# A tower of embedding, causal attention and routed MLP on one core: the values of two chunks taken together in every second step, the second norm in halves, the MLP from step 1

## The chip, the cores and the metric

One core of a Trainium2 chip runs the whole program. The metric is device time in microseconds (us) of one execution, lower is better. A comparison of two kernels is by the ratio of their times.

## The reference

For 8 batches of 2048 tokens with 64 features (all in float32):

```python
h = table[ids][:, 192:256]                      # gathered rows
x = layernorm(h)
q = concat(x@Wq@Wqc, rope(x@Wq@Wqr)); k = the same with Wkv, Wkc, Wkr; v = x@Wkv@Wv
h = h + softmax(causal(q k^T / 8)) v            # one head, T = 2048, per batch
y = layernorm(h)
a = relu(y @ Wi.T + bi)
for l in 0, 1:                                  # groups of 256 tokens share one routed expert
    a = relu(a@Ws[l] + bs[l] + a@Wr[l, expert].T + br[l, expert] + a)
out = h + a @ Wo.T + bo
```

## The kernel before

The outer loop has an iteration `b` for each batch, one more ahead of the first (-1) and one behind the last (8). In iteration `b` the attention of batch `b` is computed, the first norm, the projections and the row maxima of batch `b+1` are prepared, and the second norm and the MLP of batch `b-1` are finished. An iteration has `NS` = 20 steps `s`. Each step is one chunk of the causal score matrix: two blocks of 128 keys against (at most) 512 queries. There are 4 query blocks; block `i` takes 2i full chunks and 2 chunks at the diagonal (512 + 384 and 128 + 256 useful columns), so the chunks 0, 1, 4, 5, 10, 11, 18, 19 are diagonal ones.

The order of every engine's work is written out by hand, step by step, and all engines run the same steps in order:

- TensorE (PE): `scores` of chunk `s` into the PSUM pair `S[s % 2]` (L721, L722, two passes for each key block), after the exponential of chunk `s-2` has read that pair; then what is due at point 0 of the step; then `values` of chunk `s - LAG` (`LAG` = 2) into `Y` (L740); then what is due at point 1. The scores have 128 output columns of weights. The values use 64, one key block on each half of the array's columns, so the two halves of a chunk run side by side.
- The pieces: 40 matmuls for each batch (`piece`, L795) that VectorE reduces to row maxima (`reduce_piece`, L1036 and L1039). Of the pieces of a step the first half are "borrowed": they are written into the pair `S[(s + 1) % 2]` and so wait until the exponential of chunk `s-1` has read it. The others use the bank `M`. The next step's scores wait until the borrowed pieces are reduced.
- T events (one bank `T`, used in order): transposes of the normalised rows (`xT`), projection (`proj`, L766), transposes of q and k (`qkT`, L771), of the maxima (`mT`, L774). F events (one bank `F`, used in order): output projection of the attention (`attn`, L815), then for each of 4 token blocks `x2T` (L823), `in` (L826, L827), `mlp0`, `mlp1` (L837), `out` (L842). Tables (`T_STEADY`, `F_EVENTS`) give the step and point of each.
- ScalarE (ACT): the exponential of each chunk (L634), copies of `T`, `F` and `Y`, the relus (L621), squares for both norms (L681, L690), the high part of the second norm's result (L684).
- VectorE (DVE): the maxima, sums for the norms (`sums`, L955, L958, L960), the low parts, residual additions. In iteration 1, steps 0 to 6, it also adds the shared expert's weights to the 16 routed ones (`mlp_weights`, L943, L947).
- GpSimd (POOL): gathers (L493), centring (L507), the power -0.5 of the variance (L513, L502), normalising (L519), zeroing above the diagonal (`cut`, L540), rope (L577 to L581), residual with bias (L531).
- The DMA queue of SyncE issues the copies of q and k, the maxima's row (`mrow`), the expert weights and the outputs, in step order too.

```python
F_EVENTS = sorted(
    [(h // 2, h % 2, "attn", i) for i, h in enumerate((8, 16, 2, 4))]
    + [(min(h + 2 * j, 2 * NS - 1) // 2, min(h + 2 * j, 2 * NS - 1) % 2, k, c) for c, h in enumerate((19, 22, 29, 32))
       for j, k in enumerate(("x2T", "in", "mlp0", "mlp1", "out")) if (j, c) != (0, 0)]
    + [(10, 0, "x2T", 0)])
```

So the MLP runs in steps 10 to 19, and the T events in steps 4 to 16 with `mT` at (12, 1), (16, 0) and, in the next iteration, (2, 0), (9, 1).

## Time and profile before

| | |
|---|---|
| time, median of 3 executions (lowest to highest) | 649.95 us (648.85 to 651.0) |
| the profiled execution: time, and span from first to last instruction | 650.13 us, 648.4 us |
| busy share of the span: PE, DVE, ACT, POOL | 92%, 56%, 51%, 49% |
| granted TensorE clock, mean | 0.997 |
| scores of step 0, first start, iterations 0 to 7 | 41.2, 115.6, 192.9, 266.2, 340.2, 413.5, 487.3, 560.6 us |

The kernel has an opening (0 to 41 us), eight iterations of which those of batches 2 to 6 are alike, and a tail (from 623.3 us, the scores of the last chunk). A difference of two neighbouring starts is the length of an iteration. The busy times of PE overlap at the ends of its matmuls, since their ends are modelled; the distance from one start to the next says how long a matmul holds the engine.

### The profile page before, as it was taken

The page shows a single profiled execution, that of the slowest core. Times are in us where ns is not written, and L with a number is a line of the kernel's source. Part 1 is how long each engine was busy: PE and PEld are TensorE (multiplying, and loading weights), DVE is VectorE, ACT ScalarE, POOL GpSimd, SP SyncE. Part 2 cuts the span into 40 slices and gives each one's busy share as a digit, 9 for nine tenths or more (in the row PEclk, how much of TensorE's full clock was granted, in tenths as well). Part 3 has the DMA queues.
Part 4 walks back from the last instruction along what each step waited for, and adds up shares of the span by engine and source line. Part 5 has one row for each costly group of instructions (what it writes and reads, how often), then busy time and mean ns, then how long its engine had stood idle before and what let it go on. Part 6 is the DMA issues. An engine that isn't in the chain of part 4 may idle for free.

```text
span 648.4 us, 9306 instructions
## 1 busy us (share of the span) xinstructions
PE 595.5 (92%) x2926; PEld 376.3 (58%) x2926; DVE 360.8 (56%) x898; ACT 333.1 (51%) x537; POOL 318.3 (49%) x369
## 2 busy tenths in 40 slices
PE   0568889989999999999999999999999999999998
PEld 0344544555766566655666566655666566655566
DVE  4468746974456635674456635664367625477222
ACT  5123344345654565455655565455664465445555
POOL 5657573686436843576526843576524520143011
PEclk9999999989999999999999999999999999999999
DMA  6355754015521355106521345106530235100211
GB/s 86 65 110 135 157 99 105 6 24 127 140 59 17 78 135 122 21 11 139 138 61 16 76 105 144 30 10 141 128 73 9 63 84 139 42 17 18 81 34 49
DMA packets 52721, 50.16 MB, mean 77 GB/s; under 512 B 26114, under 2 KB 37186, under 8 KB 52674
## 3 DMA queue, kind: packets, MB, share of 16 engines
q1 hardware_dynamic: 48098, 44.59, 26.5%
q0 software_dynamic: 4096, 4.20, 7.6%
q10 hardware_dynamic: 480, 0.79, 0.5%
q8 instruction: 24, 0.39, 0.3%
q14 instruction: 23, 0.19, 0.1%
HBM read 7.47 MB, written 4.19 MB: 18 GB/s over the span
## 4 chain that ended last, share of the span: by engine, by line
PE 80%; DVE 7%; DMA 4%; issue 3%; DVEq 2%; ACT 2%; SPq 1%; POOL 1%; ACTq 0%
PE Y L740 19%; PE S L721 10%; PE S L722 9%; PE F L837 8%; PE M L795 7%; PE S L795 5%; PE T L766 4%; PE F L842 4%; PE F L815 4%; PE F L823 2%; PE T L771 2%; DMA Q<-QKl 2%; DVEq L956 1%; DMA G<-in_table,rows_all 1%; DVE pm L1039 1%
## 5 line engine op out<-in xcount | busy, mean ns | idle before, releaser
L634 ACT ACTIVATE prob<-S 128x1024 f32<-128x1024 f32 (+2 forms) x160 | 143.3, 896 | 155.8 <-PE S L722 153.2
L740 PE MATMUL Y<-prob,X 128*64 128x512 f32 (+3 forms) x640 | 158.7, 554 | 0.0
L493 POOL DMA_INDIRECT G<-in_table,rows_all x128 | 127.2, 993 | 33.0 <-issue 24.9
L721 PE MATMUL S<-Q,K 128*128 128x512 f32 (+1 forms) x320 | 129.2, 408 | 11.1 <-DVE pm L1036 4.5
L722 PE MATMUL S<-Q,K 128*128 128x512 f32 (+1 forms) x320 | 116.4, 368 | 0.0
L1039 DVE TENSOR_REDUCE pm<-M 128x1 f32<-128x512 f32 x93 | 64.1, 690 | 57.3 <-PE M L795 57.0
L1039 DVE TENSOR_REDUCE pm<-S 128x1 f32<-128x512 f32 x99 | 67.4, 688 | 46.2 <-PE S L795 46.0
L721 PEld LDWEIGHTS S<-Q,K 128*128 128x128 f32 x320 | 60.6, 190 | 36.4 <-issue 20.3
L795 PEld LDWEIGHTS M<-K,Q 128*128 128x128 f32 x146 | 27.5, 188 | 84.6 <-issue 37.9
L795 PE MATMUL M<-K,Q 128*128 128x512 f32 (+2 forms) x146 | 68.4, 469 | 1.1 <-DVE pm L1039 1.1
L621 ACT ACTIVATE hid<-F,wexp 128x256 f32<-128x256 f32 x112 | 47.0, 470 | 39.7 <-PE F L837 39.5
L795 PE MATMUL S<-K,Q 128*128 128x512 f32 (+2 forms) x174 | 62.9, 392 | 4.5 <-DMA Q<-QKl 4.5
L722 PEld LDWEIGHTS S<-Q,K 128*128 128x128 f32 x320 | 60.8, 190 | 8.5
L837 PE MATMUL F<-hid,wexp 128*128 128x256 f32 x224 | 59.0, 386 | 0.2
L1036 DVE CUSTOM_DVE_ANT_0 M<-M,edge_q 128x512 f32<-128x512 f32 (+3 forms) x53 | 31.8, 599 | 47.4 <-PE M L795 46.7
L540 POOL TENSOR_SCALAR_AFFINE_SELECT prob<-prob 128x256 f32<-128x256 f32 x64 | 27.1, 424 | 63.2 <-ACT prob L634 62.2
L577 POOL TENSOR_TENSOR rt<-QK,rope_sb 128x64 f32<-128x64 f32 x56 | 18.3, 349 | 78.6 <-ACT QK L647 78.3
L740 PEld LDWEIGHTS Y<-prob,X 128*64 128x64 f32 x640 | 32.2, 135 | 36.4 <-issue 30.8
L513 POOL TENSOR_TENSOR stat<-stat,lnc 128x16 f32<-128x16 f32 x13 | 38.6, 2966 | 26.4 <-DVE stat L960 26.3
L1036 DVE CUSTOM_DVE_ANT_0 S<-S,edge_q 128x128 f32<-128x128 f32 (+3 forms) x75 | 31.9, 426 | 25.5 <-PE S L795 25.2
L837 PEld LDWEIGHTS F<-hid,wexp 128*128 128x128 f32 x224 | 39.4, 189 | 9.8 <-ACT hid L621 4.1
L766 PE MATMUL T<-wqk,XT 128*128 128x256 f32 x124 | 34.9, 406 | 5.6 <-issue 4.5
(139 smaller groups left out, 812.3 us busy)
## 6 DMA issues: line engine op xcount, KB each, us to landing
K<-QKh SPq DMA_DIRECT2D x61, 128.0 KB, 2.4
Q<-QKh SPq DMA_DIRECT2D x61, 128.0 KB, 2.4
wexp<-experts SPq DMA_DIRECT2D x60, 129.0 KB, 2.0
K<-QKl SPq DMA_DIRECT2D x32, 128.0 KB, 2.4
Q<-QKl SPq DMA_DIRECT2D x32, 128.0 KB, 2.4
H<-G SPq DMA_DIRECT2D x8, 512.0 KB, 3.3
out<-O SPq DMA_DIRECT2D x32, 128.0 KB, 1.9
G<-in_table,rows_all POOLq DMA_INDIRECT x128, 3.7
```

The lines of the kernel that those rows point to most:

```text
L493: nc.gpsimd.indirect_dma_start(out=G[nb % 2][:, t, :], out_offset=None, in_=table_rows, in_offset=bass.IndirectOffsetOnAxis(ap=rows_all[:, ...
L513: return nc.gpsimd.tensor_tensor(st[:, 5, tiles], st[:, 4, tiles], lnc[:, 0:1].broadcast_to([P, tiles.stop - tiles.start]), ALU.pow)
L621: return nc.scalar.activation(dst, src, ACT.Relu, bias=bias)
L634: nc.scalar.activation(prob[s % PBUF][:, first:end], S[s % 2][:, first:end], ACT.Exp).then_inc(p_ready, 1)
L721: nc.tensor.matmul(dst, K1[par][:, ks], Q1[par][:, qs], start=True, stop=False)
L722: ins = nc.tensor.matmul(dst, K2[par][:, ks], Q2[par][:, qs], start=False, stop=True)
L740: ins = nc.tensor.matmul(Y[D * half:D * half + D, q0:q0 + w], X[par][:, part[0], :], prob[s % PBUF][:, col:col + w], start=first and not ( ...
L766: ins = nc.tensor.matmul(bank[:, 2 * P * j:2 * P * j + 2 * P], XT[:, P * j:P * j + P], wqk[:, :, :].rearrange("p a n -> p (a n)"), start=T ...
L795: nc.tensor.matmul(bank[:, 0:wide], Q1[q][:, P * t:P * t + P], K1[q][:, QB * g:QB * g + wide], start=True, stop=True).then_inc(m_full, 1)
L837: ins = nc.tensor.matmul(bank[:, cols], w[:, r, HID * layer:HID * layer + HID], h[:, cols], start=True, stop=True)
L1036: nc.vector.tensor_tensor_reduce(bank, bank, edge_q[:, QB - w:QB], 1.0, -KEEP, ALU.add, ALU.max, top).then_inc(m_free, 1)
L1039: nc.vector.tensor_reduce(top, bank, AX.X, ALU.max).then_inc(m_free, 1)
```

## The change

- Values: in iteration 0 as before. From iteration 1 on, an even step has none, and an odd step `s` has those of chunks `s-3` and `s-2`, one behind the other.
- A step now has three points: 0 (ahead of the values), 1 (right behind them), 2 (at the end). The events lie on slots, four for each pair of steps: the even step's point 0, and the three points of the odd step.
- Pieces: from step 10 on, one in each even step, always late and in `M`, and three in each odd step (two borrowed ahead of the values, one late).
- The MLP of a batch starts in step 1 of the next iteration and is spread over all 20 steps. For that the second norm is done in halves: tiles 0 to 7 in steps 10 to 19 of the batch's own iteration, tiles 8 to 15 in steps 3 to 11 of the next. The output projection of query block 2 moves from step 1 of the next iteration to step 15 of its own.
- Both norms take their statistics from `bn_stats` and `bn_aggr`, four tiles at a time, in place of two sums on VectorE and a square on ScalarE. On VectorE they stand behind the early pieces of an odd step or at the end of an even one, no longer ahead of a step's pieces.
- `mlp_weights` moves from steps 0 to 6 of iteration 1 to steps 12 to 17 of iteration 0.
- GpSimd's centring and power are done in halves (8 tiles) for both norms; its gathers are one or two in a step (`GATHER_AT`).

```diff
+def slot(h):
+    return h // 4 * 2 + (h % 4 > 0), max(h % 4 - 1, 0)
+TURNS_AT = {"xT": (6, 10, 18, 26), "proj": (8, 14, 22, 30), "qkT": (12, 17, 25, 33), "mT": (32, 2 * NS, 2 * NS + 4, 3 * NS)}
+T_STEADY = [(*slot(h), k, c) for k, at in TURNS_AT.items() for c, h in enumerate(at)]
+GATHER_AT = {1: 2, 2: 1, 3: 2, 5: 2, 6: 1, 8: 1, 9: 2, 10: 1, 11: 1, 12: 1, 13: 2}
+MAX_AT = {s: 3 if s % 2 else 1 for s in range(10, NS + 10)}
+MLP_AT = (1, 3, 5, 7, 11, 13, 15, 17, 21, 23, 24, 25, 27, 28, 31, 33, 35, 36, 37, 39)
+F_EVENTS = sorted([(*slot(h), "attn", i) for i, h in enumerate((9, 19, 29, 4))]
+                  + [(*slot(h), k, c) for h, (c, k) in zip(MLP_AT, ((c, k) for c in range(BLOCKS) for k in USES))])
+F_FIRST = [(4, 0, "attn", 0), (8, 0, "attn", 1), (14, 2, "attn", 2)]
...
+        def early(b, todo):
+            return (len(todo) + 1) // 2 if b <= 0 or len(todo) > 1 else 0
+        def spread_at(b, s):
+            found = [(b + 2, c) for at, c in ((17, 0), (18, 1), (19, 2)) if at == s] + [(b + 1, 3) for at in (0,) if at == s]
+            return [(nb, c) for nb, c in found if in_queue(nb)]
...
+            def centre_half(n, src, h):
+                some, wide = slice(TILES // 2 * h, TILES // 2 * h + TILES // 2), [P, TILES // 2, D]
+                nc.gpsimd.tensor_tensor(xn[n][:, some, :], src[:, some, :], mv[n][:, some, 0:1].broadcast_to(wide),
+                                        ALU.subtract)
+                nc.gpsimd.tensor_tensor(stat[n][:, 5, some], stat[n][:, 4, some],
+                                        lnc[:, 0:1].broadcast_to([P, TILES // 2]), ALU.pow).then_inc(ln_rstd[n], 1)
...
+                if s == 2 and in_queue(b + 1):
+                    pool.wait_ge(ln_rstd[0], 2 * b)
+                    pool.wait_ge(p_used, NS * b)
+                    normalise(0, X[(b + 1) % 2][:, :, 0:D - 1], slice(0, TILES))
+                for at, nb, h in ((19, b + 2, 0), (0, b + 1, 1)):
+                    if s == at and in_queue(nb):
+                        pool.wait_ge(ln_var[0], 2 * nb - 3 + h)
+                        centre_half(0, G[nb % 2], h)
...
                 todo = [(n, nb, par if left else 1 - par) for n, nb, left in pieces(b, s)]
-                half = (len(todo) + 1) // 2
-                for point in range(2):
-                    if point == 1:
-                        lb, lpar, ls = lagging(b, par, s, LAG)
-                        if exists(lb) and not ahead:
-                            values(lb, lpar, ls)
-                    now = todo[half:] if point else todo[:half]
+                half = early(b, todo)
+                for point in range(3):
+                    if point == 1 and not ahead:
+                        for lag in (LAG,) if b <= 0 else (LAG + 1, LAG) if s % 2 else ():
+                            lb, lpar, ls = lagging(b, par, s, lag)
+                            if exists(lb):
+                                values(lb, lpar, ls)
+                    now = (todo[:half], [], todo[half:])[point]
...
-            def sums(n, which, src):
-                v.tensor_reduce(st[:, 2 * which, :], src, AX.X, ALU.add)
+            def spread(n, src, c):
+                v, tiles = nc.vector, range(TPB * c, TPB * c + TPB)
+                v.drain()
+                for t in tiles:
+                    v.bn_stats(moments[:, t, :], src[:, t, :])
+                v.drain()
+                for t in tiles:
+                    v.bn_aggr(mv[n][:, t, :], moments[:, t, :])
+                if c % 2:
+                    half = slice(TPB * (c - 1), TPB * (c + 1))
+                    v.drain()
+                    v.tensor_scalar(stat[n][:, 4, half], mv[n][:, half, 1], EPS, None, ALU.add).then_inc(ln_var[n], 1)
...
-                if is_it(b, 1) and s < 7:
-                    for part in ((0, 1), (2,), (3,), (4,), (5,), (6,), (7, 8))[s]:
+                if is_it(b, 0) and s in (12, 13, 14, 15, 16, 17):
+                    for part in ((0, 1, 2), (3,), (4,), (5,), (6, 7), (8,))[s - 12]:
                         mlp_weights(part)
```

## Rows read from the trace of the kernel before

**Rows 1.** The page, part 4: the chain that ended last.

```profile
PE 80%; DVE 7%; DMA 4%; issue 3%; DVEq 2%; ACT 2%; SPq 1%; POOL 1%; ACTq 0%
```

**Rows 2.** Busy by stretch (iterations 0, 1, 4, 7): PE, PEld, DVE, ACT, POOL; clock.

```profile
41.20:115.60 74.40, 62.10 (x280) 35.60 (x278) 50.02 (x148) 29.79 (x45) 42.35 (x56) 1.00 0.55 119
115.60:192.90 77.30, 74.22 (x366) 47.17 (x366) 47.41 (x99) 40.96 (x67) 44.75 (x48) 0.98 0.33 74
...
340.20:413.50 73.30, 72.23 (x367) 46.25 (x366) 41.13 (x90) 40.93 (x67) 41.07 (x48) 1.00 0.36 80
560.60:623.30 62.70, 60.44 (x291) 35.27 (x291) 31.40 (x85) 32.40 (x49) 15.38 (x14) 1.00 0.11 32
```

**Rows 3.** In order of time (start us, duration us), PE, iteration 4, steps 0 to 2.

```profile
341.11 0.40 PE L795 MATMUL M<-K,Q 128*128 128x512 f32 x1
341.44 1.07 PE L740 MATMUL Y<-prob,X 128*64 128x512 f32 x4
342.44 0.39 PE L721 MATMUL S<-Q,K 128*128 128x256 f32 x1
342.66 0.28 PE L722 MATMUL S<-Q,K 128*128 128x256 f32 x1
342.78 0.28 PE L721 MATMUL S<-Q,K 128*128 128x256 f32 x1
...
343.01 0.39 PE L795 MATMUL M<-K,Q 128*128 128x512 f32 x1
343.24 1.02 PE L815 MATMUL F<-wv,YS 128*128 128x96 f32 x8
344.20 0.65 PE L740 MATMUL Y<-prob,X 128*64 128x128 f32 x4
344.78 0.50 PE L721 MATMUL S<-Q,K 128*128 128x512 f32 x1
```

**Rows 4.** The same view, PE, the last two chunks' values.

```profile
627.22 1.30 PE L740 MATMUL Y<-prob,X 128*64 128x512 f32 x8
628.45 0.33 PE L823 MATMUL S<-ident_keep,X2s 128*128 128x128 f32 x1
```

**Rows 5.** The same view, step 2 of iteration 4: last score matmul, its exponential.

```profile
345.60 0.40 PE L722 MATMUL S<-Q,K 128*128 128x512 f32 x1
...
346.03 1.02 ACT L634 ACTIVATE prob<-S 128x1024 f32<-128x1024 f32 x1 [0.55 <-PE S L722]
```

**Rows 6.** Groups by line and form: busy us, mean ns, idle before.

```profile
L493 POOL DMA_INDIRECT G<-in_table,rows_all x128 | 127.2, 993 | 33.0 <-issue 24.9 <-DVE rows_all L890 3.6
L621 ACT ACTIVATE hid<-F,wexp 128x256 f32<-128x256 f32 x112 | 47.0, 470 | 39.7 <-PE F L837 39.5
L513 POOL TENSOR_TENSOR stat<-stat,lnc 128x16 f32<-128x16 f32 x13 | 38.6, 2966 | 26.4 <-DVE stat L960 26.3
L540 POOL TENSOR_SCALAR_AFFINE_SELECT prob<-prob 128x256 f32<-128x256 f32 x64 | 27.1, 424 | 63.2 <-ACT prob L634 62.2
L507 POOL TENSOR_TENSOR xn<-G,stat 128x1024 f32<-128x1024 f32 x6 | 11.4, 1901 | 42.8 <-DVE stat L958 42.8
L519 POOL TENSOR_TENSOR X<-xn,stat 128x1008 f32<-128x1008 f32 x6 | 11.3, 1878 | 4.2 <-PE Y L740 4.2
L502 POOL TENSOR_TENSOR stat<-stat,lnc 128x4 f32<-128x4 f32 x8 | 9.0, 1119 | 7.9 <-DVE stat L977 7.8
L947 DVE TENSOR_TENSOR experts<-experts 128x516 f32<-128x516 f32 x8 | 7.0, 886 | 0.1
L972 DVE BATCH_NORM_STATS2 moments<-G 128x6 f32<-128x64 f32 x32 | 4.8, 212 | 5.1 <-DMA G<-in_table,rows_all 5.1
```

**Rows 7.** Instructions in order of time, PE: waits in iterations 0 and 1.

```profile
109.71 0.47 PE L721 MATMUL S<-Q,K 128*128 128x512 f32 x1 [0.98 <-DVE pm L1039]
...
137.70 0.49 PE L721 MATMUL S<-Q,K 128*128 128x512 f32 x1 [1.59 <-DVE pm L1036]
```

**Rows 8.** Busy time and clock behind that second wait.

```profile
138.00:141.40 3.40, 3.40 (x12) 2.06 (x10) 1.40 (x3) 1.30 (x2) 3.32 (x2) 0.50 0.00 0
```

More of the change, by code:

```diff
@@ L109 @@
             NS + 9: 3, NS + 10: 2}
-assert all(sum(table.values()) == NM for table in (MAX_AT, MAX_OPEN))
+assert all(sum(table.values()) == NM for table in (MAX_AT, MAX_SECOND, MAX_OPEN))
 NM_OPEN = sum(n for s, n in MAX_OPEN.items() if s < NS)
 def max_table(nb):
-    return MAX_OPEN if nb == 0 else MAX_AT
-F_EVENTS = sorted(
-    [(h // 2, h % 2, "attn", i) for i, h in enumerate((8, 16, 2, 4))]
-    + [(min(h + 2 * j, 2 * NS - 1) // 2, min(h + 2 * j, 2 * NS - 1) % 2, k, c) for c, h in enumerate((19, 22, 29, 32))
-       for j, k in enumerate(("x2T", "in", "mlp0", "mlp1", "out")) if (j, c) != (0, 0)]
-    + [(10, 0, "x2T", 0)])
@@ L124 @@
[L124 to L131 removed]
+    return (MAX_OPEN, MAX_SECOND)[nb] if nb < 2 else MAX_AT
@@ L179, in tower_kernel @@
         mean_var = sb("mean_var", [P, TILES, 2])
+        mv = [sb(f"mv{n}", [P, TILES, 2]) for n in range(2)]
         X = [sb(f"X{n}", [P, TILES, D]) for n in range(2)]
@@ L597, in step @@
                             last_deviation(c)
-                if s == 12 and before and not is_last(b):
+                if s == 7 and second_half(b):
                     pool.wait_ge(h1_done, 4 * b)
@@ L662, in step @@
                     for (ev, pt, k, c) in f_events(b):
-                        if pt != point or ev != s or not before or k in ("attn", "own", "out"):
+                        if pt != point or ev != s or not before or k in ("attn", "out"):
                             continue
@@ L871, in step @@
                     for (ev, pt, k, c) in f_events(b):
-                        if pt == point and ev == s and (attends if k in ("attn", "own") and own(k, c) else before):
+                        if pt == point and ev == s and (attends if k == "attn" and own(c) else before):
                             mlp(k, c, b)
@@ L1076, in step @@
                         first_norm(1, NORM_AT.index(s))
-                nb = normalised(b, s, "sum")
-                if nb:
-                    dve.wait_ge(*rows_in(nb))
-                    sums(0, 0, G[nb % 2][:, :, :])
-                nb = normalised(b, s, "var")
-                if nb:
-                    dve.wait_ge(ln_sq[0], nb - 1)
-                    sums(0, 1, xn[1][:, :, :])
                 todo = pieces(b, s)
-                half = (len(todo) + 1) // 2
-                for point in range(2):
-                    for n, nb, _ in (todo[half:] if point else todo[:half]):
+                half = early(b, todo)
+                for point in range(3):
+                    for n, nb, _ in (todo[:half], [], todo[half:])[point]:
                         reduce_piece(n, nb, b, s)
-                    if point == 0 and s == 9 and before and not is_last(b):
-                        dve.wait_ge(ln_h, b)
-                        low_part()
-                    for (k, c, nb) in t_events(b, s, point):
+                    if point == 1 and s % 2:
+                        norms(b, par, s)
+                    for (k, c, nb) in ((t_events(b, s, 0), [], t_events(b, s, 1) + t_events(b, s, 2))[point]):
                         if k == "qkT":
@@ L1100, in step @@
                             continue
[L1101 to L1102 removed]
+                        if k == "attn" and (attends if own(c) else before):
+                            hb, q = (b, par) if own(c) else (b - 1, 1 - par)
                             tiles = slice(TPB * c, TPB * c + TPB)
@@ L1129, in step @@
                         last_norm(3, 1 - par, part)
-                if s == 2 and before and not is_last(b):
-                    v.drain()
-                    sums(1, 0, H1[1 - par][:, :, :])
-                if s == 5 and before and not is_last(b):
-                    dve.wait_ge(ln_sq[1], b)
-                    sums(1, 1, xn[0][:, :, :])
+                if s % 2 == 0:
+                    norms(b, par, s)
             run(prologue, step)
```

215 lines of the change are left out of this document (109 added, 106 removed).

## The prediction

> **What bounds the kernel now.** I read the page's chain that ended last first: four fifths of it are PE [rows 1]. Then the busy times by stretch: in an iteration of the kind that repeats, PE is busy 72.23 of 73.30 us, while VectorE has 41.13, ScalarE 40.93 and GpSimd 41.07 [rows 2]. So there are two ways to gain: fewer or shorter turns on PE, and the few waits that are left. Iterations 0 and 1 are different: 62.10 of 74.40 and 74.22 of 77.30. The instructions in order of time then show what PE's busy time is made of. I read there the distance from one start to the next, since the ends are modelled.
>
> Three distances matter [rows 3]. A late piece of 512 columns holds PE for 0.23 us in front of the output projection (343.01 to 343.24), but 0.33 in front of a group of values (341.11 to 341.44). The values of one full-width chunk take 1.00 (341.44 to 342.44), those of the narrow diagonal chunk 0.58 (344.20 to 344.78). The first score matmul behind a group of values takes 0.22 where the next, of the same 256 columns, takes 0.12. So each group of values costs about 0.10 on the way in and 0.10 on the way out, beside its own length. Its own length is 0.42 more for 256 more columns, that is 0.84 for 512 columns and a fixed 0.16.
>
> **The pairs of values.** The trace has one place at which two chunks' values already stand together: the end, with the same shapes, chunks 18 and 19 in one run of eight matmuls. It takes 1.23 us (627.22 to 628.45) [rows 4], where 1.00 + 0.58 = 1.58 were spent apart. The two halves of the array have 512 + 128 and 384 + 256 columns, 640 each, which by the length above is 1.05 + 0.16 = 1.21. So the fixed part is paid once, and the halves even each other out: one goes on to the next chunk while the other is still at the first. A diagonal pair thus saves 0.35, and with one way in and one way out less, 0.55. Two full chunks have nothing to even out: 1.68 + 0.16 = 1.84 for 2.00, and 0.20, is 0.36; I take 0.34. The lower bound is 0.20, if nothing of the fixed part is saved there. In each of iterations 1 to 7 there are ten pairs, four diagonal, (0,1), (4,5), (10,11), (18,19), and six full: 4 x 0.55 + 6 x 0.34 = 4.2 us (3.4 by the lower bound). These lie on PE, which sets the time, so they count in full as long as no wait takes their place.
>
> The trace's 1.23 needs the halves to pass each other. The Trainium skill (TensorE: Matmul & The Clock Gate, Part 3, Packing small matmuls) says the opposite, that packed matmuls are in strict order in start and end. By that rule a diagonal pair would need 512 + 256 columns, and the saving an iteration would be that of the second rival below. The run of eight speaks against it.
>
> **Waits taken away.** PE is idle 1.07 us of a repeating iteration [rows 2]. They are waits of a projection or a maxima transpose for bank T, and of scores for borrowed pieces. An idle stretch begins at the modelled end, which is some 0.17 behind the moment at which PE is free (a piece lasts 0.40 and holds it for 0.23), so a few such waits are worth about 1.6. The new slots put a whole pair of values (1.2 to 1.8 us) or a step between two T events, which covers the copies. I take the 1.6 as gone; at least 0 of it.
>
> **Waits added.** An even step is now almost nothing but its scores: in step 8 scores (0.92) and one late piece (0.23). The first borrowed piece of the odd step waits for the even chunk's exponential. That starts 0.20 behind the scores (345.60 + 0.23 to 346.03) and lasts 1.02 [rows 5], so the piece can start 1.27 behind the scores' end, or 1.17 at a diagonal chunk. Between them stand, in step 0 to 1, a maxima transpose, a piece and four narrow score matmuls of 0.12: about 0.76, a wait of 0.4. Step 10 to 11: 0.71, a wait of 0.45. Step 8 to 9: 1.15, 0.1. The other even steps have an F or T event of 0.4 us or more in between and wait for nothing. Everything behind the piece in PE's queue waits with it: the values, T and F events. Sum 1.0. The MLP chain is tight in three places: `mlp1` of block 2 (step 14) has only one step's scores, 0.92, behind `mlp0` at the end of step 13, and the two relus between them take 2 x 0.47 [rows 6] and some 0.2 of hand-over: 0.2. `mlp0` and `mlp1` of block 3 (steps 18, 19) likewise, the latter's relus behind the exponential of chunk 18: 0.1 and 0.3. All others have a pair of values between them. Total added 1.6, between 0.5 and 4.
>
> **The norms.** ScalarE loses both squares. VectorE's new statistics are 32 `bn_stats` of 0.21 an iteration and as many aggregations, which I put at no more than that each: 7 to 13 us in place of four sums and their small operations. It then has at most 50 of 69 us, and the work stands behind the borrowed pieces, in the time of the values. Cost on PE 0; without that cover a borrowed piece would be reduced 1.2 late. GpSimd's path is longer, see the third rival.
>
> **Sum for a repeating iteration:** -4.2 - 1.6 + 1.6 = -4.2. Iterations 2 to 6: -21.0. Iteration 7 has no pieces to wait, but also none to fill gaps: now it is idle 62.70 - 60.44 = 2.26, and with `in` of block 2 only scores behind its `x2T` (0.5) and the places above I come to 2.5. So -4.2 there.
>
> **Iterations 0 and 1.** `mlp_weights` is eight additions of 0.89 [rows 6]. In iteration 1 PE waits 1.59 for a reduction behind them [rows 7], and right after this wait its clock is at half rate, 1.2 in place of 2.4 GHz, for 3.4 us [rows 8], which costs 1.7. Together with smaller waits that is the 4.0 by which 77.3 exceeds 73.3. All of it goes: 73.3 - 4.2 = 69.1. But VectorE comes out of iteration 0 late, since steps 12 to 17 now hold the additions, the output projection's part and a quarter of the norm; I add 1.5 for the first steps: 70.6, or -6.7. Iteration 0 gets 0.96 of PE for the projection of query block 2 (343.24 to 344.20) [rows 3]. It loses the 0.98 wait in front of step 18's scores [rows 7], which is the sum that stood ahead of that step's pieces, but VectorE's additions put one of about 1 us in the same place. I take +1.0 in all, from -1 (VectorE has 24 us free in the iteration and the additions fit) to +5 (they don't, with one half-rate stretch). The opening and the tail don't change; the tail has the pair of rows 4 already.
>
> **The total:** the profiled execution took 650.13, 1.73 more than its span of 648.4. 650.13 - 21.0 - 4.2 - 6.7 + 1.0 = 619.2 us. The median of the runs shown, 649.95, is 0.2 from it, so I leave it. A change of less than 0.3% (2 us) can't be told from none.
>
> **Rivals.**
> - *As above*, chance 0.60: 619.2. Its own range, 610 to 628, comes from the waits added: 0.5 an iteration gives 7 x 1.1 = 8 less, and 2.9, with 3.4 for the pairs, some 7 x 1.3 = 9 more.
> - *The halves don't pass each other*, 0.05: a diagonal pair of 768 columns is 1.26 + 0.16 = 1.42, saves 0.16 + 0.20 = 0.36, and the iteration 3.5 instead of 4.2: 619.2 + 7 x 0.7 = 624. This is what the page of the Trainium skill named above would give.
> - *GpSimd's path becomes the bound*, 0.17. From the end of step 0 (VectorE's last quarter of the first norm, there about 2.0 later) GpSimd has to centre and raise 8 tiles, zero twice, gather twice and normalise before `xT` of block 0 in step 3, point 1. The power took 1.12 for 4 tiles and 2.97 for 16, so on a line 1.74 for 8, and centring half of 1.90: 0.95 + 1.74 + 0.85 + 2.0 + 1.88 = 7.4 [rows 6], ready at 9.4; PE needs about 9.7 to get there. If a half costs as much as a whole (1.90 and 2.97), it is 9.6 in all, ready at 11.6, and PE waits 2 in each of six iterations, with the later T slots pushed by up to 1 more: 631 to 637, say 634. For it speaks the small margin of 0.3, against it that the power's own two sizes differ.
> - *The pairs save nothing*, 0.05: the ways in and out are paid inside too. Then only iteration 1's excess goes: about 645. Rows 4 speak against it.
> - *Slower: the clock*, 0.10. The many small waits in steps 0 to 1 and 8 to 14 could do what the 1.59 wait did. A half-rate stretch costs 1.7. The change has 30.9 to lose, 4.4 an iteration, so it decides from three stretches in every iteration on: 619.2 + 7 x 5.1 = 655. Against it: iteration 0 has a wait of 0.98 [rows 7] and 12 us of idle time at a clock of 1.00 [rows 2].
> - The rest, 0.03, is a mixture that ends within 0.3%.
>
> **The numbers.** Faster 0.60 + 0.05 + 0.17 + 0.05 = 0.87, same 0.03, slower 0.10. The range runs from 610 to 637: it takes in the first three cases but for their edges, and leaves out the last three, 0.18.
>
> **What the profile after should show.** Runs of eight value matmuls, 1.23 us from start to start for diagonal pairs and 1.84 to 1.88 for full ones. Iterations 2 to 6 of about 69 us, iteration 1 of about 70.6 with no half-rate stretch, iteration 0 of about 75.4. PE waits for the exponential in front of borrowed pieces in steps 1 and 11 (0.4 each). GpSimd's half power near 1.7 and no wait of a transpose L763 for X. Wrong would be: full pairs at 2.00; any wait over 1 us that returns in each iteration; half-rate stretches; VectorE late into iteration 1 by several us.

## The result and the profile after

The changed kernel takes 619.81 us, the median of 4 executions (618.49 to 620.59), beside 649.6 for the kernel before on the same chip. The ratio of their times is 0.954, with a 95% interval from 0.9522 to 0.9558. The profiled execution took 619.45 us, with a span of 617.7 at a mean granted clock of 0.999. The forecast was 619.2.

The chain that ended last, of the kernel after (page, part 4), beside [rows 1]:

```profile
PE 70%; DVE 9%; POOL 6%; DMA 5%; issue 4%; ACT 3%; SPq 2%; DVEq 1%; ACTq 0%
```

Busy by stretch of the kernel after: iterations 0, 1, 4 and 7, the stretches of [rows 2], with the same columns (the last two are the DMA share and GB/s):

```profile
41.50:117.90 76.40, 63.47 (x289) 36.88 (x287) 58.40 (x199) 29.39 (x45) 46.45 (x60) 1.00 0.54 119
117.90:188.30 70.40, 67.66 (x363) 47.31 (x363) 42.09 (x156) 38.58 (x65) 43.41 (x55) 1.00 0.33 81
...
327.40:397.00 69.60, 68.45 (x368) 47.89 (x367) 42.15 (x151) 38.72 (x66) 42.01 (x55) 1.00 0.34 84
536.00:591.20 55.20, 54.20 (x282) 36.35 (x282) 30.25 (x94) 29.81 (x47) 11.75 (x14) 1.00 0.11 34
```

The chain now runs through VectorE and GpSimd for 15% of the span, where it was 8% [rows 1]: their ends are closer to setting PE's starts. In iteration 4 PE's busy time fell from 72.23 to 68.45, and its idle time hardly changed: 1.15 in place of 1.07. By stretch, from the first starts of step 0's scores:

| stretch | before | after | change | forecast |
|---|---|---|---|---|
| opening | 41.2 | 41.5 | +0.3 | 0 |
| iteration 0 | 74.4 | 76.3 | +1.9 | +1.0 |
| iteration 1 | 77.2 | 70.4 | -6.8 | -6.7 |
| iterations 2 to 6 | 367.7 | 347.7 | -20.0 | -21.0 |
| iteration 7 and tail | 87.8 | 81.7 | -6.1 | -4.2 |
| span | 648.4 | 617.7 | -30.7 | -30.9 |

Iteration 7 and the tail are one row here: their boundary, the scores of the last chunk, shifts, because the values of chunk 16 now come behind it.

PE in order of time, kernel after, iteration 4, steps 0, 1, 3, 5 and 13. It answers to [rows 3] and [rows 4]; brackets hold the idle time ahead of an instruction and what ended it:

```profile
328.94 0.28 PE L749 MATMUL S<-Q,K 128*128 128x256 f32 x1
329.47 0.73 PE L822 MATMUL S<-K,Q 128*128 128x512 f32 x2 [0.26 <-ACT prob L668]
330.05 0.60 PE L850 MATMUL F<-ident_keep,X2s 128*128 128x128 f32 x4
330.58 1.30 PE L767 MATMUL Y<-prob,X 128*64 128x512 f32 x8
331.80 0.50 PE L822 MATMUL M<-K,Q 128*128 128x512 f32 x1
...
337.27 1.32 PE L767 MATMUL Y<-prob,X 128*64 128x512 f32 x8
338.79 0.41 PE L790 MATMUL T<-ident_keep,X 128*128 128x128 f32 x2 [0.20 <-POOL X L537]
...
343.83 1.94 PE L767 MATMUL Y<-prob,X 128*64 128x512 f32 x8
345.70 0.44 PE L790 MATMUL T<-ident_keep,X 128*128 128x128 f32 x2
...
372.08 1.30 PE L767 MATMUL Y<-prob,X 128*64 128x512 f32 x8
373.67 0.41 PE L790 MATMUL T<-ident_keep,X 128*128 128x128 f32 x2 [0.28 <-DVE QKl L1140]
```

The diagonal pair holds PE for 1.22 us (330.58 to 331.80), the full pair for 1.87 (343.83 to 345.70). The piece in step 1 starts 0.53 behind the last score matmul, which holds PE for 0.12, so it waited 0.41. In step 11 such a wait is 0.47 and in step 9 it is 0.14. The two last waits of the fence are for normalised rows (`xT` of block 0, for GpSimd, in step 3) and for bank T (`xT` of block 3, for VectorE, in step 13). From start to start, with the 1.22 of the pair ahead taken off, they are worth 1.52 - 1.22 = 0.30 and 1.59 - 1.22 = 0.37.

GpSimd, kernel after, iteration 4, steps 0 to 3: from VectorE's last statistics to the normalised rows.

```profile
330.90 1.05 POOL L529 TENSOR_TENSOR xn<-G,mv 128x512 f32<-128x512 f32 x1 [3.08 <-DVE stat L992]
331.90 1.64 POOL L531 TENSOR_TENSOR stat<-stat,lnc 128x8 f32<-128x8 f32 x1
333.50 0.41 POOL L558 TENSOR_SCALAR_AFFINE_SELECT prob<-prob 128x256 f32<-128x256 f32 x1
334.08 1.05 POOL L514 DMA_INDIRECT G<-in_table,rows_all  x1 [0.17 <-issue]
335.43 0.94 POOL L514 DMA_INDIRECT G<-in_table,rows_all  x1 [0.30 <-issue]
336.39 0.41 POOL L558 TENSOR_SCALAR_AFFINE_SELECT prob<-prob 128x256 f32<-128x256 f32 x1
336.77 1.87 POOL L537 TENSOR_TENSOR X<-xn,stat 128x1008 f32<-128x1008 f32 x1
```

The half centring takes 1.05 and the half power about 1.7 (the group of `L531` has a mean of 1704 ns); GpSimd is occupied nearly without a gap until 338.64, and the transpose starts at 338.79.

PE at the end of iteration 0 and the start of iteration 1: first the kernel before, where a wait stands in front of iteration 1's first scores that [rows 7] do not show, then the kernel after.

```profile
115.63 0.47 PE L721 MATMUL S<-Q,K 128*128 128x512 f32 x1 [1.01 <-issue]
```

```profile
111.90 0.47 PE L748 MATMUL S<-Q,K 128*128 128x512 f32 x1 [1.33 <-DVE pm L1092]
...
117.85 0.47 PE L748 MATMUL S<-Q,K 128*128 128x512 f32 x1 [1.02 <-issue]
...
120.13 0.51 PE L822 MATMUL M<-K,Q 128*128 128x512 f32 x1 [1.23 <-DVE pm L1092]
```

The wait in front of step 18's scores grew from 0.98 to 1.33, the one in front of iteration 1's first scores is as it was (1.01, now 1.02), the one of 1.23 behind it is new, and the 1.59 is gone. In this profiled execution no stretch runs at half rate until the last microsecond of the span; the one of [rows 8] is gone. That need not hold of each execution: the slowest of the four (620.59 us) has a mean granted clock of 0.997, which is as much as one stretch of 3.4 us at half rate gives.

### The profile page after: what moved, and what is told of

It reads as the page before. It is cut to its first block, busy times and chain, and to the rows that moved or that the text cites. A ratio compares the mean times of both kernels' runs of the same rounds, so it can differ in the third digit from the quotient of the medians.

```text
span 617.7 us, 9829 instructions
## 1 busy us (share of the span) xinstructions
PE 565.5 (92%) x2926; PEld 387.0 (63%) x2926; DVE 365.6 (59%) x1295; ACT 318.5 (52%) x531; POOL 322.4 (52%) x410
## 4 chain that ended last, share of the span: by engine, by line
PE 70%; DVE 9%; POOL 6%; DMA 5%; issue 4%; ACT 3%; SPq 2%; DVEq 1%; ACTq 0%
PE Y L767 16%; PE S L748 8%; PE F L864 8%; PE S L749 8%; PE M L822 5%; PE S L822 5%; PE T L793 4%; PE F L869 4%; PE F L842 4%; DMA Q<-QKl 2%; DVE pm L1092 2%; POOL G L514 2%; PE T L790 2%; PE F L850 2%; PE T L798 2%
## 5 line engine op out<-in xcount | busy, mean ns | idle before, releaser
L767 PE MATMUL Y<-prob,X 128*64 128x512 f32 (+3 forms) x640 | 137.3, 542 | 0.0
L748 PE MATMUL S<-Q,K 128*128 128x512 f32 (+1 forms) x320 | 123.5, 390 | 9.0 <-DVE pm L1092 3.3
L749 PE MATMUL S<-Q,K 128*128 128x512 f32 (+1 forms) x320 | 115.9, 367 | 0.0
L1092 DVE TENSOR_REDUCE pm<-M 128x1 f32<-128x512 f32 x83 | 57.2, 689 | 69.7 <-PE M L822 69.7
L1092 DVE TENSOR_REDUCE pm<-S 128x1 f32<-128x512 f32 x109 | 72.2, 684 | 13.7 <-PE S L822 13.3
L767 PEld LDWEIGHTS Y<-prob,X 128*64 128x64 f32 x640 | 44.5, 136 | 52.3 <-issue 42.2
L1089 DVE CUSTOM_DVE_ANT_0 M<-M,edge_q 128x512 f32<-128x512 f32 (+3 forms) x69 | 37.4, 542 | 60.0 <-PE M L822 59.5
L822 PE MATMUL S<-K,Q 128*128 128x512 f32 (+2 forms) x168 | 58.3, 404 | 7.9 <-DMA Q<-QKl 4.1
L531 POOL TENSOR_TENSOR stat<-stat,lnc 128x8 f32<-128x8 f32 x26 | 44.3, 1704 | 0.0
L822 PEld LDWEIGHTS S<-K,Q 128*128 128x128 f32 x168 | 30.3, 194 | 20.3 <-ACT prob L668 10.8
L681 ACT ACTIVATE QK<-T 128x512 f32<-128x512 f32 x31 | 18.5, 598 | 41.3 <-PE T L793 41.3
```

What stands on the lines that cost most here:

```text
L531: nc.gpsimd.tensor_tensor(stat[n][:, 5, some], stat[n][:, 4, some], lnc[:, 0:1].broadcast_to([P, TILES // 2]), ALU.pow).then_inc(ln_rstd[n ...
L748: nc.tensor.matmul(dst, K1[par][:, ks], Q1[par][:, qs], start=True, stop=False)
L749: ins = nc.tensor.matmul(dst, K2[par][:, ks], Q2[par][:, qs], start=False, stop=True)
L767: ins = nc.tensor.matmul(Y[D * half:D * half + D, q0:q0 + w], X[par][:, part[0], :], prob[s % PBUF][:, col:col + w], start=first and not ( ...
L822: nc.tensor.matmul(bank[:, 0:wide], Q1[q][:, P * t:P * t + P], K1[q][:, QB * g:QB * g + wide], start=True, stop=True).then_inc(m_full, 1)
L1089: nc.vector.tensor_tensor_reduce(bank, bank, edge_q[:, QB - w:QB], 1.0, -KEEP, ALU.add, ALU.max, top).then_inc(m_free, 1)
```

## The experiments

Every ratio is against the kernel before, run on the same chip, with a 95% interval. A "repeating iteration" is one of the iterations that are alike.

**1. The new slots without the pairs.** The kernel after, with one chunk's values in every step.

```diff
-                        for lag in (LAG,) if b <= 0 else (LAG + 1, LAG) if s % 2 else ():
+                        for lag in (LAG,):
```

> The changed kernel, but each step again has one chunk's values (those of two steps before), at the new point 1. Turn theory (the gain is what a group of values costs on the way in and out, and the evening out of the diagonal pairs): 4 x 0.55 + 6 x 0.34 = 4.2 us more in each of 7 iterations, 29.7, less the waits for the exponential in steps 1, 9 and 11, which go (0.41 + 0.14 + 0.47 = 1.0 each, about 6.5): 619.8 + 23 = 643. Rival (the gain comes from the new slots, the early MLP and the norms, and the pairs matter little): within 5 us of 619.8.

Measured 644.96 us, ratio 0.9923 (0.9907 to 0.994). Its iteration 4:

```profile
338.70:412.20 73.50, 71.69 (x368) 45.79 (x367) 42.07 (x150) 38.81 (x66) 41.75 (x54) 1.00 0.33 80
```

The repeating iteration is 73.5, as before the change, with 1.8 us idle. The turn theory gave 643 and the rival a time near 619.8, so the rival falls. Slots, norms and MLP order alone gave about 5 us, all outside the repeating iterations: iteration 1 is 73.9, iteration 7 with the tail 84.4 in place of 87.8. Put on top of them, the pairs give 644.96 - 619.81 = 25.1.

**2. The pairs without the new slots.** The kernel before, with the values taken as in the change and all else in its place.

```diff
-                        lb, lpar, ls = lagging(b, par, s, LAG)
-                        if exists(lb) and not ahead:
-                            values(lb, lpar, ls)
+                        for lag in (LAG,) if b <= 0 else (LAG + 1, LAG) if s % 2 else ():
+                            lb, lpar, ls = lagging(b, par, s, lag)
+                            if exists(lb) and not ahead:
+                                values(lb, lpar, ls)
```

> The kernel before with nothing changed but the values: from iteration 1 on none in even steps and two chunks' in odd steps. Turn theory: 649.6 - 29.7 = 620 if the old tables give no new waits, 625 to 632 with waits of up to 1.5 us an iteration for exponentials and for bank T. Rival (slots and MLP bring the gain): not under 645.

Measured 677.63 us, ratio 1.0416 (1.0391 to 1.0441): slower, which no theory had. Busy by stretch in a repeating iteration of this kernel:

```profile
356.20:433.00 76.80, 69.93 (x367) 47.95 (x366) 39.77 (x90) 40.84 (x67) 41.86 (x48) 1.00 0.33 76
```

What PE waits for in that iteration (us in total, times, longest):

```profile
PE M L795 <- DVE pm L1040: 2.0, 3, 1.0
PE S L721 <- DVE pm L1037: 1.4, 1, 1.4
PE F L823 <- ACT hid L621: 0.7, 1, 0.7
...
PE T L771 <- ACT XT L645: 0.6, 1, 0.6
```

And the second of them in order of time, PE, with the pair of values ahead of it, in the same stretch:

```profile
370.81 1.94 PE L740 MATMUL Y<-prob,X 128*64 128x512 f32 x8
372.68 0.50 PE L795 MATMUL M<-K,Q 128*128 128x512 f32 x1
...
374.06 0.39 PE L795 MATMUL M<-K,Q 128*128 128x512 f32 x1
375.82 0.47 PE L721 MATMUL S<-Q,K 128*128 128x512 f32 x1 [1.37 <-DVE pm L1037]
```

The pair is as short as in the kernel after (370.81 to 372.68, 1.87), and PE is busy 2.3 us less than in [rows 2]. But it is idle 76.80 - 69.93 = 6.9 in place of 1.07. The even step has lost the values that stood between its borrowed piece and the next step's scores; now these scores follow at once and wait for VectorE. The same happens in front of an MLP event that waits for a relu, and between two T events. The clock has a small part in the total. The execution shown is the slowest of the four (680.84 us, mean granted clock 0.990), with four stretches at half rate in iterations 0 and 1; iteration 0, which the edit leaves as it was, took 78.0 us in it in place of 74.4. The execution at a mean clock of 1.000 took 675.28 us, still 25.6 more than the kernel before.

**3. The shared expert's additions moved, nothing else.** The kernel before, with `mlp_weights` in steps 12 to 17 of iteration 0.

```diff
-                if is_it(b, 1) and s < 7:
-                    for part in ((0, 1), (2,), (3,), (4,), (5,), (6,), (7, 8))[s]:
+                if is_it(b, 0) and s in (12, 13, 14, 15, 16, 17):
+                    for part in ((0, 1, 2), (3,), (4,), (5,), (6, 7), (8,))[s - 12]:
```

> The kernel before with only the additions to the experts' weights moved from steps 0 to 6 of iteration 1 to steps 12 to 17 of iteration 0. My reckoning: iteration 1 loses its 4.0 us over the others, with no stretch at half the clock, and iteration 0 gains about 1, since the sums of the norm still stand ahead of the pieces there: 646 to 647. Rival (the additions only move their wait): within 1 us of 649.6.

Measured 647.7 us (10 executions), ratio 0.9972 (0.9963 to 0.9982). Iterations 0 and 1:

```profile
41.50:117.40 75.90, 62.07 (x280) 35.51 (x279) 55.47 (x158) 29.89 (x45) 43.16 (x56) 1.00 0.54 117
117.40:190.70 73.30, 72.22 (x365) 46.27 (x365) 41.06 (x89) 40.92 (x67) 41.88 (x48) 1.00 0.34 78
```

Iteration 1 is now a repeating one (73.3), at clock 1.00, so all of its excess was the additions and what they set off. Iteration 0 pays 1.5 for it, in place of the 1 expected, and the total stayed above the expected 646 to 647. The half-rate stretch of [rows 8] is not in every execution of the kernel before: all 13 on this chip have a mean clock of 0.999 or 1.000, where one such stretch makes 0.997, and their median is 649.63, only 0.5 under the profiled 650.13.

**4. Do the halves pass each other?** The kernel after, with the two key blocks of the odd diagonal chunks on each other's half of the array. Then one half has 512 + 256 columns and the other 128 + 384. The sum computed is the same.

```diff
-                for half, part in enumerate(parts):
+                for half, part in enumerate(parts[::-1] if s in CUT and s % 2 else parts):
```

> The changed kernel, but in the second chunk of a diagonal pair the two key blocks change places, so that the halves of the array have 512 + 256 and 384 + 128 columns in place of 640 each. If the halves run on by themselves: a diagonal pair takes 1.42 for 1.22 us, 28 pairs, +5.6: 625.4. If both halves must end each chunk together: no change, 619.8.

Measured 622.75 us, ratio 0.9589 (0.957 to 0.9608). A diagonal pair of this kernel, step 1 of iteration 4:

```profile
331.35 1.50 PE L767 MATMUL Y<-prob,X 128*64 128x512 f32 x8
332.78 0.51 PE L822 MATMUL M<-K,Q 128*128 128x512 f32 x1
```

From start to start 1.43, where the even split takes 1.22. Worked out from the forecast's length for 768 columns it was 1.42. So a pair lasts as long as its longer half, and each half runs on without waiting for the other. The Trainium skill (TensorE: Matmul & The Clock Gate, Part 3, Packing small matmuls) would have packed matmuls start and end in strict order; with that the swap would change nothing (768 columns either way), and the trace disagrees. The total moved less than four pairs of 0.21 in each iteration: the repeating iteration grew from 69.56 to 69.83, because the two waits of steps 3 and 13 stand right behind diagonal pairs and took up most of it. In iteration 7, which has no such T events, the growth is in full (55.2 to 56.0).

**5. Events ahead of the borrowed pieces.** The kernel after; in steps 1, 9 and 11 the F event of point 0 is issued before the borrowed pieces, to stand where PE waits for the exponential.

```diff
                     now = (todo[:half], [], todo[half:])[point]
+                    soon = point == 0 and b > 0 and s in (1, 9, 11)
+                    if soon:
+                        for (ev, pt, k, c) in f_events(b):
+                            if pt == 0 and ev == s and (attends if k == "attn" and own(c) else before):
+                                mlp(k, c, b)
                     if now:
...
-                        if pt == point and ev == s and (attends if k == "attn" and own(c) else before):
+                        if pt == point and ev == s and (attends if k == "attn" and own(c) else before) and not soon:
```

> The changed kernel, but in steps 1, 9 and 11 (from iteration 1 on) TensorE takes the step's MLP event ahead of the borrowed pieces, which wait for the even chunk's exponential. If these waits are what I take them for, 0.41 + 0.14 + 0.47 us an iteration, they vanish under the event (0.44 and 0.86 long): about 1.0 less in each of 6 to 7 iterations, 619.8 - 6.5 = 613.5. Rival (the pieces are reduced later and the next scores or a maxima transpose wait instead): no change, 619 to 620.

Measured 614.71 us, ratio 0.9467 (0.9446 to 0.9488). PE, step 1 and step 3 of iteration 4:

```profile
326.17 0.60 PE L850 MATMUL F<-ident_keep,X2s 128*128 128x128 f32 x4
326.58 0.73 PE L822 MATMUL S<-K,Q 128*128 128x512 f32 x2
...
335.89 0.41 PE L790 MATMUL T<-ident_keep,X 128*128 128x128 f32 x2 [0.74 <-POOL X L537]
```

The piece follows the transposes without a gap. Step 1 went from 4.02 to 3.58, step 9 from 6.21 to 5.97, step 11 from 6.18 to 5.60: 1.26 won. But step 3 went from 4.92 to 5.43, since GpSimd's rows are not earlier. The iteration is 68.75, a gain of 0.81 where 1.0 was expected.

**6. The two unforeseen waits.** The kernel after, with no gather in step 1 (GpSimd's queue is shorter ahead of the normalisation) and `xT` of block 3 one slot later.

```diff
-TURNS_AT = {"xT": (6, 10, 18, 26), ...
+TURNS_AT = {"xT": (6, 10, 18, 27), ...
-GATHER_AT = {1: 2, 2: 1, 3: 2, 5: 2, 6: 1, 8: 1, 9: 2, 10: 1, 11: 1, 12: 1, 13: 2}
+GATHER_AT = {2: 1, 3: 2, 5: 2, 6: 1, 7: 1, 8: 2, 9: 2, 10: 1, 11: 1, 12: 1, 13: 2}
```

> The changed kernel with two small moves: GpSimd's two gathers of step 1 go to steps 7 and 8, behind the normalising of step 2, and the transpose of block 3's rows goes from step 13, point 1, to point 2. If GpSimd's path (0.29 us of waiting in step 3) and the low part of q and k (0.36 in step 13) are what holds TensorE there, an iteration loses up to 0.65, in 5 of them: 619.8 - 3.2 = 616.6. Rival (the projection behind it, or the rotation, waits instead): no change.

Measured 617.36 us, ratio 0.9502 (0.9482 to 0.9522). The iteration is 69.1, with 0.25 less in step 3 and 0.11 less in step 13. So most of the wait in step 3 is gone, and most of the one in step 13 is not.

**7. The norms' statistics ahead of the pieces.** The kernel after, with VectorE's statistics of an odd step at its start.

```diff
+                if s % 2:
+                    norms(b, par, s)
                 todo = pieces(b, s)
...
-                    if point == 1 and s % 2:
-                        norms(b, par, s)
```

> The changed kernel, but VectorE's parts of the norms stand ahead of an odd step's pieces, as they stood before the change, in place of behind the borrowed ones. If the place matters, the next scores wait up to 1.2 us in steps 3, 17 and 19: +2 to +3 an iteration, 635 to 640, and iteration 0 loses most. If the pair of values covers it (3.2 us or more of TensorE between the pieces and the next scores, against 1.2 + 2 x 0.7 on VectorE): within 1.5 us of 619.8, all of it in iteration 0.

Measured 624.4 us, ratio 0.9604 (0.9566 to 0.9642): 4.6 more than the kernel after, where at most 1.5 was expected. The repeating iterations are only 0.15 to 0.4 longer (69.7 and 70.0 by turns), so VectorE has slack there, and the cover that I had named is hardly needed. The loss is in iteration 0: 81.4 in place of 76.3. PE, step 18 of that iteration, and then the stretch around it by busy time and clock:

```profile
113.33 0.77 PE L748 MATMUL S<-Q,K 128*128 128x512 f32 x1 [2.47 <-DVE pm L1092]
113.90 0.63 PE L749 MATMUL S<-Q,K 128*128 128x512 f32 x1
114.32 0.52 PE L748 MATMUL S<-Q,K 128*128 128x384 f32 x1
```

```profile
109.00:124.00 15.00, 10.51 (x31) 5.20 (x30) 10.02 (x47) 3.06 (x4) 4.43 (x5) 0.74 0.30 71
```

The wait of 1.33 has become 2.47, and behind it the clock is at its lower level, 1.2 GHz: two score matmuls of 512 columns start 0.42 apart (113.90 to 114.32), where 0.23 is usual. Steps 18 and 19, which lie in this half-rate stretch, took 4.47 and 5.29 in place of 2.44 and 3.51, so 3.8 of the 5.1 lost in this iteration are lost there. The four executions say the same: the one at a mean clock of 1.000 took 621.86 us, 2 more than the kernel after, and the others, at 0.997, 0.995 and 0.992, took 623.34, 626.55 and 625.47. By that one execution the place of the statistics by itself costs about 2 us, near the 1.5 expected; the rest comes with the clock.

**8. Pairs in iteration 0 too.** The kernel after, with values in odd steps only from the start, and none ahead of its place.

```diff
-                ahead = b == 0 and s in (2, 6, 12)
+                ahead = False
...
-                        for lag in (LAG,) if b <= 0 else (LAG + 1, LAG) if s % 2 else ():
+                        for lag in (LAG + 1, LAG) if s % 2 else ():
```

> The changed kernel with the values of iteration 0 in pairs too (there, steps 2, 6 and 12 also lose their values ahead of the scores). By the turn theory 4.2 us less of TensorE, but TensorE is idle 12.9 of 76.4 us there, and waits for VectorE and for copies, which the even steps without values no longer cover: 616 to 619. Rival (iteration 0 is bound by those waits, and the cover is worth more than the turns): slower, 622 to 630.

Measured 625.44 us, ratio 0.9629 (0.9589 to 0.9668). Iteration 0 took 80.4 in place of 76.3. What PE waits for in it:

```profile
PE S L748 <- DMA Q<-mrow: 5.4, 2, 2.9
```

In the kernel after this is 2.6 us in all. PE is idle 16.3 us of the iteration (80.40 - 64.08), in place of 12.9, so the even steps' single values did cover something. But behind these two longer waits, of 2.57 and 2.88 us, the clock fell too, twice for 3.4 us, where the kernel after has none:

```profile
42.00:62.00 20.00, 15.51 (x68) 11.54 (x67) 14.76 (x53) 7.70 (x12) 11.71 (x14) 0.91 0.47 115
62.00:82.00 20.00, 16.25 (x73) 10.75 (x73) 11.77 (x33) 6.63 (x11) 8.77 (x15) 0.91 0.51 125
```

All four executions have a mean clock under 1, and the lower it is the slower they are: 622.58 us at 0.997, 624.08 at 0.995, 626.8 at 0.989, 627.19 at 0.986. So the loss of 5.6 us is the lost cover and the half rate that followed it, together. Each execution's mean clock is low enough for a half-rate stretch or more, so the runs don't show what the cover is worth alone.

**9. Does GpSimd's path set the start of step 3's transpose?** The kernel after, with one more power of 8 tiles ahead of the real one in the first norm, written to an unused row.

```diff
+                if n == 0:
+                    nc.gpsimd.tensor_tensor(stat[n][:, 3, some], stat[n][:, 4, some],
+                                            lnc[:, 0:1].broadcast_to([P, TILES // 2]), ALU.pow)
```

> The changed kernel with one more power of 8 tiles (1.7 us, its result unused) in each half of the first norm's centring on GpSimd, steps 19 and 0. If GpSimd's path to the transpose of block 0 in step 3 already ends last there (0.29 us of waiting, no margin), it is 1.7 later at least: TensorE waits 1.7 more in each of six iterations, 619.8 + 10 = 630, and up to 640 if both powers count. If the path has slack that the short wait hides, or something later covers it: 620 to 623.

Measured 628.84 us, ratio 0.9684 (0.9654 to 0.9715). PE, step 3 of iteration 4:

```profile
344.42 0.65 PE L770 MATMUL Y<-prob,X 128*64 128x128 f32 x4 [0.38 <-POOL prob L561]
346.34 0.41 PE L793 MATMUL T<-ident_keep,X 128*128 128x128 f32 x2 [1.27 <-POOL X L540]
```

Step 3 went from 4.92 to 6.77, the iteration from 69.56 to 71.32. The added 1.7 us of GpSimd's time are on the critical path in full: this path has no margin left. That holds for iterations 1 to 5, which grew by 1.6 to 1.8 each. Iteration 6 did not grow (69.43 beside 69.46), against the "six iterations" expected: there is no batch 8 to gather for, so no gather stands in GpSimd's queue ahead of the normalisation.

**10. Edits 5 and 6 together.** The kernel after with both diffs.

> The changed kernel with the events ahead of the borrowed pieces in steps 1, 9, 11 and with the moved gathers and transpose, both edits of before together. Alone they gave 5.1 and 2.4 us, and in the first one 0.5 us an iteration was lost again to GpSimd's path in step 3, which the second one shortens: 619.8 - 5.1 - 2.4 - 2.5 = 609.8. If the losses have another cause: 612.3 or more.

Measured 609.72 us (609.58 to 610.05), ratio 0.9387 (0.936 to 0.9414): 10.1 us under the kernel after, more than the two apart (5.1 + 2.5), as expected. The iteration is 67.87, and PE has next to nothing idle in it by the modelled ends:

```profile
323.00:390.90 67.90, 67.79 (x368) 47.94 (x367) 42.93 (x151) 38.49 (x66) 42.04 (x55) 1.00 0.35 86
```

**11. The additions earlier.** Kernel 10, with the additions of the expert weights in steps 11 to 15 of iteration 0, ahead of the crowded end.

```diff
-                if is_it(b, 0) and s in (12, 13, 14, 15, 16, 17):
-                    for part in ((0, 1, 2), (3,), (4,), (5,), (6, 7), (8,))[s - 12]:
+                if is_it(b, 0) and s in (11, 12, 13, 14, 15):
+                    for part in ((0, 1), (2, 3, 4), (5, 6), (7,), (8,))[s - 11]:
```

> As the kernel with both edits, and the additions to the experts' weights in iteration 0 one to two steps earlier (steps 11 to 15, with parts 2, 3, 2, 1, 1 in place of 3, 1, 1, 1, 2, 1 in steps 12 to 17). Iteration 0 has waits of 1.3 and 1.0 us for VectorE in its last steps and 1.2 at the start of iteration 1. If VectorE's late work there causes them, 1 to 2 us less than the kernel with both edits; if not, the same.

Measured 610.08 us, ratio 0.939 (0.9363 to 0.9417): no gain. Iteration 0 is 0.2 shorter and iteration 1 0.8 longer (70.2 against 69.43). PE at the start of iteration 1 in this kernel, and clock of a stretch of it:

```profile
117.81 0.47 PE L748 MATMUL S<-Q,K 128*128 128x512 f32 x1 [1.03 <-issue]
...
120.10 0.69 PE L822 MATMUL M<-K,Q 128*128 128x512 f32 x1 [1.24 <-DVE pm L1097]
```

```profile
120.10:124.00 3.90, 3.90 (x15) 2.90 (x17) 2.77 (x13) 1.09 (x2) 1.01 (x2) 0.56 0.00 0
```

The two waits are still there, and here the clock fell behind them. In kernel 10 the same two waits (1.02 and 1.23) left it at 1.00. The third wait, in front of iteration 0's step 18, did shrink, from 1.33 to 0.73, but steps 13 and 15 grew by 0.3 each. Nor is the clock what ate a gain: the one execution of this kernel at a mean clock of 1.000 took 610.11 us, the three at 0.997 took 609.79 to 610.32.

## Why the prediction came out as it did

**The total was right, and some of its terms were not.** The forecast sum was -30.9, the measured one -30.7; errors of up to 1.9 us in four stretches cancelled. That the total came within 1 us is luck in that measure; the main term is not.

**The length of the pairs: right.** Forecast 1.23 and 1.84 to 1.88, measured 1.22 and 1.87. Experiment 4 shows the reason too, that the halves run independently; the second rival falls with it. Compared with experiment 1 the pairs take 73.52 - 69.56 = 3.96 off a repeating iteration, near the 4.2 of the sum, though only roughly a check of it, since the two kernels have different waits (PE idle 1.81 and 1.15). This also settles the rival by which the pairs save nothing.

**"They count in full as long as no wait takes their place": right, and it was the sentence on which the change turned.** I had not worked out what would happen without it. The pairs alone cost some 27 us (experiment 2: 0.0416 of 650), the slots alone save 5 (experiment 1), both together save 30. So the new slots are not a small helper worth "1.6 taken away, 1.6 added". They replace the cover that the single values gave: without them 6.9 us are idle in an iteration.

**Waits added: a term too small, 1.6 forecast, about 2.3 measured.** The places that I named came out close: step 1 0.41 (0.4), step 11 0.47 (0.45), step 9 0.14 (0.1), `mlp1` of block 2 0.26 (0.2), `mlp0` and `mlp1` of block 3 0.17 and 0.14 (0.1 and 0.3). Together 1.59. Two were missing. `xT` of block 0 waits 0.30 for GpSimd, where I had a margin of 0.3 in hand and had written that no transpose would wait for X. `xT` of block 3 in step 13 waits 0.37 for bank T, against the step that said that the slots' spacing "covers the copies"; there VectorE's copy comes late. With them the sum is 2.26. Experiments 5 and 6 shorten the iteration by 0.81 and 0.46, and together by 1.69: what experiment 5 gave back in step 3 for want of GpSimd's rows comes through once they are earlier. With 4.2 for the pairs, 2.3 for these and 1.6 for the waits taken away the iteration would be 69.8; it is 69.56. Which of the other terms holds the remaining 0.2 stays open. (The 73.3 is iteration 4's; two of the kernel before's five repeating iterations took 73.7 and 74.0, which is why the table has -20.0 for the five and not 5 x 3.8.)

**GpSimd's path: the rival's mechanism is real, its size was not.** The half power took 1.70 (forecast 1.74), the half centring 1.05 (0.95), so a half doesn't cost as much as a whole and PE waits 0.30 and not 2. The margin of 0.3 went in two places. From the end of step 0 (328.59) VectorE took 2.3 us to its last statistics, not 2.0, and GpSimd's chain took 7.7 (330.90 to 338.64), not 7.4, with 0.47 of it idle around the gathers. The rows were ready after 10.05 us, not 9.4, and PE came for them after 9.9, not 9.7. Experiment 9 shows the path at its limit: 1.7 us more on GpSimd are 1.76 more in the iteration.

**Iteration 1: right by two errors.** The excess of 4.0 went away, as experiment 3 shows by itself. The iteration is 0.84 longer than a repeating one, where I had 1.5 for VectorE's late start, and the repeating one is 0.46 longer than I had. Nor does the 1.7 for the half-rate stretch in that 4.0 hold of the median execution, which has no such stretch and is still only 0.5 under the profiled one (experiment 3).

**Iteration 0: +1.9 in place of +1.0.** I expected a wait of about 1 us in front of step 18's scores. It is 1.33. The one of 1.02 in front of iteration 1's first scores is not new, the kernel before has it as well (1.01). Moving the additions alone costs 1.5 (experiment 3); with the 0.96 of the projection that would be 2.5, so something else in the iteration gave 0.6 back. The starts of the scores place it in step 13: 3.63 us long in experiment 3, but 3.05 in the kernel after and 3.02 before the change. What gave it back there is not tested; the norm's sums, which stand ahead of the pieces in experiment 3 and not in the kernel after, are one candidate. Experiment 11 moved the additions away from the crowded end: the wait of 1.33 shrank, the work cost as much earlier on, and the two waits at the start of iteration 1 stayed. Experiments 7 and 8 show that this iteration is the fragile one: each lost 4 to 5 us in it, a good part of it at half rate.

**Iteration 7 and tail: -6.1 in place of -4.2.** I had 2.5 us of waits there, as before the change. Experiment 1, which has the slots but not the pairs, takes 3.4 off this stretch and the pairs then 2.7. PE is idle 55.20 - 54.20 = 1.0 in the iteration, in place of 2.26. So waits went away that I had left in place. But there is also a piece of bookkeeping that the forecast missed. It booked the projection of query block 2 as 0.96 us more in iteration 0 and nowhere as less. In the kernel before, iteration 7 has five output projections, of query blocks 2 and 3 of batch 6 and of 0, 1 and 2 of batch 7; in the kernel after, block 2 of batch 6 isn't among them. PE's busy time and count of these matmuls, and those of their weight loads, in iteration 7 before and after:

```profile
560.60:623.30 62.70, 5.23 (x40) 5.00 (x40) 1.00 0.11 32
536.00:591.20 55.20, 4.29 (x32) 4.03 (x32) 1.00 0.11 34
```

Eight matmuls less are the 0.96. Against them stand two pieces more in iteration 7 (20 in place of 18, counted in the two traces), some 0.5. So of the 1.9 by which this row beat its forecast about 0.5 is work that had moved, and the rest is waits.

**The norms: "cost on PE 0" nearly holds in the repeating iterations even without the cover** (experiment 7: +0.15 to +0.4). The cover matters in iteration 0. VectorE's busy time in the iteration went from 41.13 to 42.15, well under the 50 that I had allowed.

**The clock: no half-rate stretch in the profiled execution,** as forecast. The waits of the repeating iteration are all under 0.5 us. Experiments 2, 7, 8 and 11 show the rival's mechanism in iterations 0 and 1, behind waits of 1 to 2.9 us. That is far from three in every iteration. The price of 1.7 us for each stretch is not borne out: in kernels 10 and 11 the executions at a mean clock of 0.997, one stretch, and those at 0.999 or 1.000 lie within 0.6 us of each other, and in experiment 8 the 0.011 between the highest and the lowest clock, some four stretches, go with 4.6 us, by which one would cost about 1.2.

## What to carry to other kernels

A group of instructions that is put together with another to save its turns leaves a hole where it stood. Before crediting the turns, list what it covered there, each reduction, exponential and copy that had its length to finish, and give each another cover; here that decided between -30 us and +27. When a margin is worked out as 0.3 us from a chain of five durations, price both signs of it; a trial that doubles one instruction of that chain shows at once whether the path sets the end. And before a loss is put down to an order of work, look at the clock of each execution: in experiments 7 and 8 much of it came with stretches at half rate that only some executions had, or had more of.

## What the runs showed of the hardware

- Two 64-column halves of the array run on through their own matmuls without waiting for each other: 640 columns on each in 1.22 us from start to start, 768 on one and 512 on the other in 1.43, with the same eight matmuls.
- The clock's fall behind waits has no sharp edge in a single wait's length. Waits of 1.02 and 1.23, some two microseconds apart, left it at 1.00 in one kernel and were followed by a stretch at 0.56 in another, each as one profiled execution shows it. A wait of 1.59 was followed by half rate in the kernel before [rows 7, 8], and a wait of 1.59 in experiment 7 was not (clock 1.00 from 49 to 58 us):

```profile
51.41 0.47 PE L748 MATMUL S<-Q,K 128*128 128x512 f32 x1 [1.59 <-DMA Q<-mrow]
```

- It also differs between executions of one kernel: the mean granted clock of kernel 10 was 1.000, 0.999, 0.999 and 0.997 in its four, that of experiment 7 between 0.992 and 1.000.
- The power on GpSimd costs 1.70 us for 8 elements of each partition, on the line between the 1.12 for 4 and the 2.97 for 16 of [rows 6].
